# Cross-attention and feed-forward block: the first query rows' fill goes to the front of VectorE's program, and the wait for it from SyncE to TensorE

## The edit

The fill of `q_rows[0]` moves from VectorE's third step to the front of its program, ahead of all steps. The fill of `q_rows[1]` stays where it was. SyncE no longer waits for the fill of query rows; TensorE waits for it before the first scores of the first two groups. SyncE's wait for the ones of `k_rows` moves from before a group's row copies (`rows_free`) to before its mask copy (`mask_rows`), the only one of these copies that writes into the filled partitions.

```diff
--- before.py
+++ after.py
@@ -272,12 +272,11 @@
                 if g.live:
                     for half in range(2):
                         alone(sp, sp_passed, shifted_mm[half], g.count(GB, -GB))
+
+            def mask_rows(g):
+                if g.live:
                     if g.first(2):
                         sp.wait_ge(k_rows_set, g.at + 1)
-                        sp.wait_ge(q_rows_set, g.at + 1)
-
-            def mask_rows(g):
-                if g.live:
                     alone(sp, sp_passed, mask_parts_done, g.count(1, 1))
                     sp.dma_start(k_rows[g.parity][ROWS_PRODUCTS:ROWS_MASK, :, :],
                                  mask_parts[:, :].unsqueeze(1).to_broadcast((3, HEADS, T))).then_inc(k_rows_in[g.parity], 16)
@@ -762,12 +761,12 @@
                 values_out(g[2])
                 hidden_bottom(g[5], 2)
                 if st.k == 2 and not st.in_loop:
-                    set_query_ones(0)
                     set_query_ones(1)
                 query_statistics(g[0])
                 if st.k == 3 and not st.in_loop:
                     weights_lo("wo")
 
+            set_query_ones(0)
             over_steps(dve, 6, run_step)
         @block.tensor
         def _(pe):
@@ -793,6 +792,8 @@
             def plain(g, j, half):
                 if g.live:
                     if j == 0 and half == 0:
+                        if g.first(2):
+                            pe.wait_ge(q_rows_set, g.at + 1)
                         until(pe, q_rows_in[g.parity], g.half(96, 96))
                         until(pe, k_rows_in[g.parity], g.half(112, 112))
                     until(pe, probs_done[half], g.count(GB, j))
```

## What the kernel has to compute

```python
# x: 64 x 128 x 256, ctx: 64 x 128 x 256, mask: 64 x 1 x 1 x 128; 16 heads of 16, inner width 1024
def attention(ctx, q_in, mask, ...):
    v = (ctx @ Wv + bv).reshape(N, L, H, D)
    k = (ctx @ Wk + bk).reshape(N, L, H, D)
    q = (q_in @ Wq + bq).reshape(N, L, H, D)
    energy = jnp.einsum('nqhd,nkhd->nhqk', q, k)
    energy = jnp.where(mask == 0, jnp.float32(-1e+20), energy)
    attn = jax.nn.softmax(energy / np.sqrt(D), axis=3)
    return jnp.einsum('nhqk,nkhd->nqhd', attn, v).reshape(N, L, E) @ Wo + bo

x = x + attention(ctx, layernorm(x), mask, ...)
x = x + (relu(layernorm(x) @ W1 + b1) @ W2 + b2)
```

## The kernel as it stood

| | |
|---|---|
| time, median of 3 | 872.61 us (872.15 to 872.81) |
| the profiled execution's own time | 872.9 us |
| its span | 871.1 us |
| TensorE matmul busy | 818.5 us, 94% |
| TensorE weight load busy | 771.4 us, 89% |
| VectorE busy | 635.4 us, 73% |
| GpSimd busy | 527.8 us, 61% |
| ScalarE busy | 518.7 us, 60% |

### Its profile

How to read it: one execution, slowest core, us unless ns; L and a number is a source line. 1 busy time by engine, 2 the same in 40 slices (tenths; PEclk the granted TensorE clock), 3 DMA queues, 4 the chain that set the end, 5 groups by cost and what they waited for, 6 DMA issues and landing times.

```text
span 871.1 us, 27476 instructions
## 1 busy us (share of the span) xinstructions
PE 818.5 (94%) x9024; PEld 771.4 (89%) x9024; DVE 635.4 (73%) x1163; ACT 518.7 (60%) x967; POOL 527.8 (61%) x685
## 2 busy tenths in 40 slices
PE   3557999999999999999999999999999999999987
PEld 3446899999999999999999999999999999999887
DVE  4337877777887788778878887787788777876642
ACT  4225666666676666666766666666666666665533
POOL 7327767666666775666667756566677665665330
PEclk9578999999999999999999999999999999999999
DMA  5445444434544444445445444444444444433110
GB/s 139 147 137 171 130 131 142 147 114 135 144 128 119 144 145 142 122 123 146 129 117 146 146 141 119 125 147 129 117 146 146 136 121 123 139 105 113 50 50 26
DMA packets 106503, 110.52 MB, mean 127 GB/s; under 512 B 13664, under 2 KB 93408, under 8 KB 106208
## 3 DMA queue, kind: packets, MB, share of 16 engines
q1 hardware_dynamic: 103200, 109.23, 42.8%
q10 hardware_dynamic: 3264, 0.79, 0.4%
HBM read 32.91 MB, written 8.39 MB: 47 GB/s over the span
## 4 chain that ended last, share of the span: by engine, by line
PE 89%; issue 3%; DVE 2%; POOL 2%; ACT 2%; DMA 1%; SPq 1%; POOLq 0%; DVEq 0%; ACTq 0%
PE bank_A L780 31%; PE bank_C L780 17%; PE bank_B L780 16%; PE scores L790 13%; PE attn_ps L824 7%; PE bank_C L834 4%; PE attn_ps L805 1%; DMA q_rows<-max_rows 1%; SPq L288 1%; DVE scores L640 1%; ACT probs L540 0%; POOL k_rows L354 0%; POOL n_var L421 0%; ACT hid_hi L563 0%; DMA k_rows<-mask_parts 0%
## 5 line engine op out<-in xcount | busy, mean ns | idle before, releaser
L640 DVE TENSOR_REDUCE scores<-scores 128x8 f32<-128x1024 f32 x128 | 157.4, 1230 | 32.5 <-PE scores L790 23.4
L540 ACT ACTIVATE probs<-scores 128x1024 f32<-128x1024 f32 x128 | 124.1, 1022 | 57.0 <-PE scores L790 57.0
L780 PE MATMUL bank_A<-w_hi,hid_lo 128*128 128x256 f32 x512 | 148.5, 290 | 1.6 <-DVE hid_lo L671 0.8
L780 PE MATMUL bank_A<-w_lo,hid_hi 128*128 128x256 f32 x512 | 144.5, 282 | 0.0
L780 PE MATMUL bank_A<-w_hi,hid_hi 128*128 128x256 f32 x512 | 144.3, 282 | 0.0
L421 POOL TENSOR_SCALAR c_var<-c_mv 128x2 f32<-128x2 f32 x32 | 6.1, 191 | 192.6 <-DVE c_mv L628 192.6
L698 DVE RECIPROCAL denom<-denom 128x256 f32<-128x256 f32 x64 | 111.2, 1739 | 2.2 <-DMA denom<-attn_raw 2.2
L780 PEld LDWEIGHTS bank_A<-w_hi,hid_lo 128*128 128x128 f32 x512 | 97.1, 190 | 8.3 <-issue 6.1
L780 PEld LDWEIGHTS bank_A<-w_lo,hid_hi 128*128 128x128 f32 x512 | 97.0, 189 | 0.0
L780 PEld LDWEIGHTS bank_A<-w_hi,hid_hi 128*128 128x128 f32 x512 | 96.9, 189 | 0.0
L790 PE MATMUL scores<-k_rows,q_rows 99*128 99x128 bf16 x1024 | 77.6, 226 | 11.6 <-DMA k_rows<-mask_parts 4.2
(11 more groups left out here) (118 smaller groups left out, 2607.6 us busy)
## 6 DMA issues: line engine op xcount, KB each, us to landing
q_rows<-q_parts SPq DMA_DIRECT2D x192, 128.0 KB, 2.4
k_rows<-k_parts SPq DMA_DIRECT2D x192, 128.0 KB
x_in<-in_x SPq DMA_DIRECT2D x32, 256.0 KB, 3.2
ctx_in<-in_ctx_t SPq DMA_DIRECT2D x32, 256.0 KB, 3.4
x_res<-in_x SPq DMA_DIRECT2D x32, 256.0 KB, 2.7
numer<-attn_raw SPq DMA_DIRECT2D x32, 256.0 KB, 2.4
denom<-attn_raw SPq DMA_DIRECT2D x32, 256.0 KB, 2.4
out<-x_bias SPq DMA_DIRECT2D x32, 256.0 KB, 2.3
```

Of the source, the lines that this page charges most:

```text
L540: nc.scalar.activation(probs[:, half * 8:half * 8 + 8, :], scores[half][:, :, :], ACT.Exp, scale=SCORE_SCALE).then_inc(probs_done[half], 1)
L640: nc.vector.tensor_reduce(minus_max[:, half * 8:half * 8 + 8], scores[half][:, :, :], axis=AX.X, op=ALU.max, negate=True).then_inc(max_don ...
L780: ins = nc.tensor.matmul(out_ap, lhs(a, k), rhs(b, k), start=first and n == 0, stop=last and n == len(runs) - 1)
```

## Expected

It took TensorE, 94% busy, to wait twice for row copies while the pipeline fills. 872.6 - 4.4 - 3.3 = 864.9 us, with residual rows 864.6; range 861.8 to 868.3.

## Timing with the edit

New time over old: 0.9869, so faster.

The changed kernel takes 860.77 us (median of 4 runs, 860.48 to 861.63) against 872.57 us before on the same chip (median of 4): 11.8 us faster, ratio 0.9869 with a 95% interval of 0.9854 to 0.9884. On another chip, later, it took 861.38 us against 871.48 us: ratio 0.9893, interval 0.9871 to 0.9914.

What follows compares the result with a forecast made beforehand.

Steps and rivals of the forecast that it cites:

- the copies could leave as soon as their parts were ready: First group's row copies: without the fill in the way SyncE starts near 15.36 us instead of 19.76.
- the fill costs nothing at the front of VectorE's program: Start of VectorE's program: no visible cost, as its work at 3.58 us follows 2.50 us of waiting for a transfer.
- the second group's scores would next be held by TensorE's own projection of the third group's queries: Second group: TensorE projects the third group's queries first, from 54.61 us for some 2.9 us, until 57.6.
- nothing later takes an earlier start away: Behind the pipeline fill: all follows by dependencies, and TensorE at 94% busy has no slack to swallow an earlier start.
- the first wait: First group's scores, waiting for row copies: start near 26.3 us instead of 30.72, 4.4 us earlier.
- The second wait: Second group's scores, waiting for row copies: start at 57.6 us instead of near 60.9, another 3.3 us.
- some tenths for the residual rows: Residual rows, loaded behind the copies, also come earlier: may give some tenths more, 864.6 us instead of 864.9.
- a threat that could eat the gain: Slower case: fills hinder each other by 1 us, gains meet weight loads or TensorE's clock: 873.5 us; slower 0.02.

Runs made afterwards that it cites:

- the repeat: The changed kernel run once more, unaltered, beside the kernel before: 861.38 us against 871.48 us, ratio 0.9893.

## Review

### Why the prediction was wrong in size

**Main cause of the outcome: TensorE stopped waiting for SyncE's row copies.** In the first 80 us TensorE needed each of the first two groups' rows, and SyncE stood before a fill of ones that its copies didn't touch. With the fill of the query rows at the front of VectorE's program, the first scores started at 26.75 instead of 30.72 us. With only the mask copy waiting for GpSimd's fill, the second group's scores, which had started at 61.13 after 3.46 us of idle time, started at 52.39 without any. With the query part alone the kernel took 868.6 us and with the key part alone 867.1, against 872.0 before on that chip: 3.4 and 4.9 us. The whole change gave 11.8 and 10.1 us on two other chips.

**What was right.** That the copies could leave as soon as their parts were ready: SyncE began at 15.37, 15.36 was forecast. That the fill costs nothing at the front of VectorE's program: it ran from 1.57 for the same 1.76 us as before, beside GpSimd's own fill, and the first statistics started at 3.46, before 3.58. That the second group's scores would next be held by TensorE's own projection of the third group's queries, not by the mask copy: it landed in that time, and the scores followed the projection with no gap. That nothing later takes an earlier start away: the two traces are 10.35 us apart when the changed kernel is at 69 us, and 11.3 at the end.

**The two terms of the sum.** The prediction gave the first wait 4.4 us and the second 3.3. The first measured 3.97: the keys' projection ran at half clock in that execution, so the key copies began at 17.73, 2.36 behind the queries' and not 2.0 as SyncE's issues alone would have it. In another execution of the changed kernel they began 2.0 behind, and the scores came 4.46 us earlier. The second wait gave 3.66; the forecast had put the end of the projection at 57.6, where its own figures give 57.5, and the scores before near 60.9, where they started at 61.13. Together 7.6 where 7.7 was forecast.

**The step that failed: that these two waits are all, with some tenths for the residual rows.** Of the 11.3 us between the two traces only 7.6 lie in the two waits; for the other 3.7 the sum had 0.3. The prediction took TensorE's clock only as a threat that could eat the gain, and it closed its range at 861.8. The trace of the kernel before already showed the granted clock at 0.52 and 0.50 of the full 2.4 GHz between 20 and 40 us, the half clock of 1.2 GHz, and at 0.66 between 70 and 80, so matmuls of this stretch could become shorter at a higher clock. In the first trace of the changed kernel they did. Here is the chain of work that ended last in the kernel before, from the plain scores of the first group's second sequence to the second group's values:

```profile
41.01 1.95 PE scores L790 x16
42.96 1.70 PE attn_ps L824 x32
44.65 1.64 PE bank_C L780 x12
```

and after:

```profile
37.95 0.62 PE scores L789 x8
38.57 1.01 PE attn_ps L825 x32
39.58 1.62 PE bank_C L779 x12
```

The stretch from the first of the sequence's scores (in the changed kernel eight of them ran earlier, at 37.04) to the end of the last projection took 5.28 us before (41.01 to 46.29) and 4.16 after (37.04 to 41.20): 1.12 us by the clock. The same stages one group later took 6.58 (72.18 to 78.76) and 5.68 (62.73 to 68.41): another 0.90. The distance of 11.3 us between the traces is then 3.97 + 1.11 up to GpSimd's second fill, 3.66 by the second wait, 0.71 between the second group's two scores, 0.90 by the clock, 0.12 up to 78 us, and 0.83 in all the rest. That rest is 0.2 up to 828 us, 1.5 between 828 and 834 us of the kernel before, and 0.8 lost behind the last issue. Between 820 and 840 us the kernel before was granted 0.97 and 0.86 of the clock, where the changed one had 1.00. The parts are those of one pair of executions: in the other one of the changed kernel the values in front of GpSimd's second fill took 5.7 us, so the 1.1 us weren't there, while the second wait gave 4.3 and the stretch between the second group's scores 1.9.

The Trainium skill, "TensorE: Matmul & The Clock Gate", section "HAM oscillation — how this bites in real kernels", puts the cost of such stretches at their length times the share of the clock that is held back. By the rows in tens of microseconds over the first 110 us the kernel before has 44 us at half clock and the changed one 27, so the page's rule would give an estimate of 8.6 us for the difference. The traces of the first pair show 2.0 us on the chain in the two places measured: TensorE spent much of the half-clock time waiting, such as 7.1 of the 10 us from 20 to 30 us in the kernel before.

**How much of it was the clock.** With its waits filled by matmuls that nothing reads, so that the granted clock was 0.83 to 1.00 in every ten microseconds up to 110, the kernel before took 868.9 us and the changed one 859.0. So some 10 us of the difference are there with the clock nearly equal (0.994 and 0.993 on average in the traces), against 10.1 and 11.8 without the filling. That leaves 0 to 2 us for the clock, which is no more than these runs scatter: with filled waits the kernel before took 866.7 to 872.9 us. In this pair of traces the two waits and the stretch between the second group's scores make up all of it: the first scores came 3.33 us earlier, the second group's first another 4.82 and its second another 1.77, 9.92 together. The second wait is worth more at full clock, for the projection ahead of it took 2.9 us at half clock and takes 1.5 at full clock, and the copies were waited for so much longer.

**The residual rows.** The prediction gave them "some tenths". On the chain they were more. In the kernel before they were loaded behind the second group's copies, and GpSimd's deviation of the fourth group came so late that it ran beside a VectorE operation. From the timelines of GpSimd and VectorE before:

```profile
65.59 2.58 POOL L421 TENSOR_SCALAR n_var<-n_mv 128x2 f32<-128x2 f32 x1
```

```profile
65.84 2.27 DVE L620 TENSOR_TENSOR w_lo<-w_raw,w_hi 128x2048 fp32r<-128x2048 f32 x1
```

and after:

```profile
52.38 0.19 POOL L420 TENSOR_SCALAR n_var<-n_mv 128x2 f32<-128x2 f32 x1
```

A 0.19 us operation took 2.58 us, and ScalarE's normalisation, the key parts and the exponentials stood behind it. The Trainium skill, "SBUF — State Buffer", section "SBUF: two separate sides", says that a VectorE operation with two SBUF inputs and a GpSimd operation that reads SBUF exclude each other for a whole instruction, and that the one that starts first holds the port. The rows of before agree in the end of the wait: GpSimd's operation ended at 68.17, 0.06 us behind VectorE's at 68.11. They don't show the order, for GpSimd's recorded start is 0.25 us the earlier one.

From the second group's first scores to its second, the kernel before took 11.05 us, and 10.95 with filled waits; with only the query part moved, which leaves this load late, it was 10.70. With only the wait for the key ones moved, which brings this load forward too, it was 9.51, and with only the load moved 9.29. In the changed kernel it was 9.18 with filled waits, 9.20 in one execution as it is, and 10.34 in the other, where the keys' projection in between ran at half clock. So the stretch became 1.5 to 1.8 us shorter in every trace where the load came early and that projection ran at full clock. But with only the load moved the median time stayed (871.7 against 871.5 us), though the execution traced, the fastest of 12, took 869.0. What the load is worth in the time of the changed kernel is therefore not shown.

**What stays open.** The clock pattern differs between executions of one kernel. In the runs of the kernel before on the third chip, that of the repeat, those granted a mean clock of 0.978 took 869.0 and 869.3 us, those granted 0.972 took 871.5 to 873.0, and those in between 870.1 to 873.7. The 11.8 us of the first chip and the 10.1 of the other agree within their intervals, and which is nearer the truth was not settled. Of each kernel there are only one or two traces, so how the 3.7 us outside the two waits divide between the clock and the residual rows is not settled either: the parts changed from one execution to the other. Why the clock fell near the end of the kernel before, and whether it does so in every execution, was not tested.

### What to carry to other kernels

Let a transfer wait for exactly what its own bytes need, and put the rest of the wait where those bytes are used: a queue that issues in order passes every needless wait on to all that stands behind it. When transfers move forward in such a queue, give every transfer behind them a term in the sum, and follow what waits for it. When a change takes idle time away from TensorE, read the granted clock of the stretch before you close the sum: there is time in the matmuls too, but only in those that stand on the chain. A fill at the front of an engine's program is free if the engine waits there for its first transfer anyway.

### What the runs showed of the hardware

Useless matmuls in TensorE's waits made a whole kernel faster: 109 of them in the first 80 us took 3.1 us off 872.0 (ratio 0.9961, interval 0.9937 to 0.9984), as the granted clock between 20 and 40 us went from about 0.5 to 1.00 and 0.83. And a 128x2 operation on GpSimd took 2.58 us instead of 0.19 beside a VectorE subtraction of 2.27 us, and ended 0.06 us behind it. Where the subtraction was shorter (0.66 us, in the run with only the load moved), the operation took 0.54 us and again ended 0.06 us behind it. A VectorE fill of 1.76 us beside a GpSimd fill of 1.80 us slowed neither.
